# A top-k mixture of experts on eight cores: transposes one step earlier, and the output bias through a PSUM bank of its own

## The edit

The transposes of the next expert's tile 0 stand behind the last quarter of the first half, those of tiles 1 to 3 behind quarters 0 to 2 of the second. The eight b2 matmuls an expert are replaced by two into bank 4, before pieces 4 and 6 of stage 1. VectorE writes their product with the gate to outsb, and the evict of a tile multiplies by the gate and adds what stands there. The load of a b2 row waits for the b2 matmuls two experts earlier, instead of for that expert's last output.

```diff
@@ gpsimd, b2load(e)
                 if e >= 2:
-                    gpsimd.wait_ge(s_tffn, out_done(e - 2, 1, NS - 1))
+                    gpsimd.wait_ge(s_b2m, 2 * (e - 1))
@@ tensor
+            def t_b2(e, hh):
+                tensor.wait_ge(s_b2p[e % 2], 16 * (e // 2 + 1))
+                if hh == 0:
+                    tensor.wait_ge(s_idx, min(e + 2, E))
+                else:
+                    tensor.wait_ge(s_b2v, 2 * e + 1)
+                tensor.matmul(bank[4][:], ones_b[:], b2bf2[e % 2][0:1, 512 * hh:512 * (hh + 1)],
+                              start=True, stop=True).then_inc(s_b2m, 1)
+
@@ tensor, stage 1
                 for g8 in range(8):
                     if g8 == 2 and e + 1 < E:
                         t_dispatch(e + 1)
+                    if g8 == 4 or g8 == 6:
+                        t_b2(e, g8 // 2 - 2)
                     gi = e * NPC + g8
@@ tensor, between the stages
-                tensor.wait_ge(s_b2p[e % 2], 16 * (e // 2 + 1))
                 if e > 0:
                     tensor.wait_ge(s_vffn, VB)
@@ tensor, stage 2
                                 mm = tensor.matmul(PS4[sN][:],
                                                    h1T(8 * q + f)[:, 128 * sN:128 * (sN + 1)],
                                                    slot[gi % RING][:, f, :],
-                                                   start=(q == 0 and f == 0), stop=False)
+                                                   start=(q == 0 and f == 0),
+                                                   stop=(q == 3 and f == 7))
                             if q == 3:
-                                mm = tensor.matmul(PS4[sN][:], ones_b[:],
-                                                   b2bf2[e % 2][0:1, 512 * hh:512 * (hh + 1)],
-                                                   start=False, stop=True)
                                 mm.then_inc(s_tffn, 1)
                         if q < 3:
                             mm.then_inc(s_tffn, 1)
-                        if hh == 1 and e + 1 < E:
-                            t_exT(e + 1, q)
+                        if e + 1 < E and hh == 0 and q == 3:
+                            t_exT(e + 1, 0)
+                        if e + 1 < E and hh == 1 and q < 3:
+                            t_exT(e + 1, q + 1)
@@ vector, per expert
                 if e + 1 < E:
                     picks(e + 1)
                     slots_of(e + 1)
+                if e > 0:
+                    vector.wait_ge(s_gsc, 16 * NS * e)
+                else:
+                    vector.wait_ge(s_x1st, 16 * NG)
                 for hh in range(2):
+                    vector.wait_ge(s_b2m, 2 * e + hh + 1)
+                    for sN in range(NS):
+                        ins = vector.tensor_scalar(outsb[:, sN, 512 * hh:512 * (hh + 1)],
+                                                   bank[4][:], G2[e % 2][:, sN:sN + 1],
+                                                   None, ALU.mult)
+                    ins.then_inc(s_b2v, 1)
+                for hh in range(2):
+                    vector.wait_ge(s_b2v, 2 * e + hh + 1)
                     for i in range(NS):
                         sN = S_ORDER[hh][i]
-                        if hh == 0 and i == 0 and e > 0:
-                            vector.wait_ge(s_gsc, 16 * NS * e)
+                        hs = slice(512 * hh, 512 * (hh + 1))
                         vector.wait_ge(s_tffn, out_done(e, hh, i))
-                        vector.tensor_scalar(outsb[:, sN, 512 * hh:512 * (hh + 1)],
-                                             PS4[sN][:], G2[e % 2][:, sN:sN + 1],
-                                             None, ALU.mult).then_inc(s_vffn, 1)
+                        vector.scalar_tensor_tensor(outsb[:, sN, hs], PS4[sN][:],
+                                                    G2[e % 2][:, sN:sN + 1], outsb[:, sN, hs],
+                                                    ALU.mult, ALU.add).then_inc(s_vffn, 1)
```

More of the change, by code:

```diff
@@ L268, in build_program @@
         s_b2p = [sem("s_b2a"), sem("s_b2b")]
+        s_b2m = sem("s_b2m")
+        s_b2v = sem("s_b2v")
         s_tffn = sem("s_tffn")
```

## The computation

```python
x = layernorm(x + linear_attention(x))             # feature size 64, causal
logits = x @ Wg.T                                  # 8 experts
G, I = top_k(swapaxes(softmax(logits), 1, 2), 512) # each expert picks 512 tokens
ex  = take(x, I)                                   # (E, 512, 1024)
h1  = gelu(ex @ W1 + b1)                           # (E, 512, 4096)
out = G[..., None] * (h1 @ W2 + b2)                # (E, 512, 1024)
x = layernorm(x + zeros.at[I].add(out))
```

## Baseline

| | before |
|---|---|
| time, median of 3 (us) | 1223.47 |
| the profiled execution: its time / its span (us) | 1223.13 / 1221.6 |
| spans of the 8 cores (us) | 1211.6 to 1221.6 |
| mean granted clock, core 5 | 0.905 |
| PE busy (us, share) | 1023.5, 84% |
| ACT / DVE / POOL busy | 22% / 16% / 15% |
| DMA queue q0, share of 16 engines' span | 79.4% |
| chain that ended last | PE 81%, DVE 6%, DMA 4% |
| weight loads: number, size, time to landing | 128, 1024 KB, 31.4 us |

### One profiled run, no edit

How to read it: one execution, slowest core, us unless ns; L and a number is a source line. 1 busy time by engine, 2 the same in 40 slices (tenths; PEclk the granted TensorE clock), 3 DMA queues, 4 the chain that set the end, 5 groups by cost and what they waited for, 6 DMA issues and landing times.

```text
span 1221.6 us, 12638 instructions; the slowest of 8 cores (1211.6 to 1221.6 us)
## 1 busy us (share of the span) xinstructions
PE 1023.5 (84%) x4875; PEld 457.7 (37%) x4875; DVE 194.6 (16%) x565; ACT 272.4 (22%) x407; POOL 181.3 (15%) x225
## 2 busy tenths in 40 slices
PE   2767205999999999999999999999999999999600
PEld 0322102444444444444444444444444444444200
DVE  1455671000100010001000100100010000000043
ACT  0333103310241123013301330133013301330044
POOL 0013303200302030103200320032002200200200
PEclk9666557999999999999999999999999999999855
DMA  9677978999999999999999999999999999920289
GB/s 269 200 249 163 225 129 140 173 189 173 174 167 182 171 174 162 189 172 159 163 188 175 145 164 188 167 142 168 187 164 153 173 182 172 164 48 1 36 237 346
DMA packets 38521, 208.30 MB, mean 171 GB/s; under 512 B 4352, under 2 KB 4736, under 8 KB 21568
## 3 DMA queue, kind: packets, MB, share of 16 engines
q0 software_dynamic: 27968, 163.61, 79.4%
q1 hardware_dynamic: 9552, 42.73, 10.4%
q10 hardware_dynamic: 944, 1.17, 0.3%
HBM read 303.98 MB, written 37.75 MB: 280 GB/s over the span
## 4 chain that ended last, share of the span: by engine, by line
PE 81%; DVE 6%; DMA 4%; issue 3%; ACT 3%; POOL 1%; ACTq 1%; DVEq 0%; POOLq 0%; SPq 0%
PE bank L554 37%; PE bank L575 37%; DMA b1f<-b 2%; PE bank L580 2%; DVE sq_scr L733 2%; PE bank L531 1%; ACT ring L945 1%; DMA x1acc<-outsb,idx 1%; DMA ring<-x1acc 1%; ACT exT L916 1%; PE bank L424 1%; PE bank L407 1%; PE bank L486 1%; DVE ring L706 1%; PE bank L488 1%
## 5 line engine op out<-in xcount | busy, mean ns | idle before, releaser
L554 PE MATMUL bank<-exT,ring 128*128 128x512 bf16 x2048 | 454.7, 385 | 13.3 <-ACT exT L916 12.8
L575 PE MATMUL bank<-ring,big 128*128 128x512 bf16 x2048 | 456.5, 379 | 0.0
L554 PEld LDWEIGHTS bank<-exT,ring 128*128 128x128 bf16 x2048 | 201.7, 99 | 260.4 <-issue 28.5
L575 PEld LDWEIGHTS bank<-ring,big 128*128 128x128 bf16 x2048 | 194.8, 98 | 236.2 <-issue 12.7
L927 ACT ACTIVATE big<-bank,b1f 128x512 bf16<-128x512 f32 x256 | 175.9, 688 | 287.2 <-PE bank L554 287.2
L330 POOL DMA_DIRECT2D ring<-w x128 | 73.8, 587 | 470.0 <-PE bank L554 203.5
L821 DVE TENSOR_SCALAR outsb<-bank,G 128x512 f32<-128x512 f32 x64 | 48.0, 751 | 599.6 <-PE bank L580 599.6
L916 ACT ACTIVATE exT<-bank 128x1024 bf16<-128x1024 bf16 x32 | 32.5, 1024 | 455.5 <-PE bank L531 455.5
L354 POOL DMA_INDIRECT x1acc<-outsb,idx x32 | 50.7, 1583 | 107.8 <-DVE outsb L821 99.4
L338 POOL DMA_INDIRECT exg<-x1bf,idx x32 | 33.1, 1035 | 146.3 <-DVE idx L803 139.6
L802 DVE COPY dg<-bank 128x20 f32<-128x20 f32 x8 | 1.4, 179 | 293.3 <-DMA x1acc<-outsb,idx 264.1
(11 more groups left out here) (151 smaller groups left out, 316.5 us busy)
## 6 DMA issues: line engine op xcount, KB each, us to landing
ring<-w POOLq DMA_DIRECT2D x128, 1024.0 KB, 31.4
big<-xT SPq DMA_DIRECT2D x4, 2048.0 KB, 14.4
ring<-x1acc SPq DMA_DIRECT2D x16, 512.0 KB, 14.0
out<-ring SPq DMA_DIRECT2D x16, 512.0 KB, 16.9
ring<-x SPq DMA_DIRECT2D x3, 2048.0 KB, 20.4
x1acc<-ring SPq DMA_DIRECT2D x3, 2048.0 KB, 9.6
x1bf<-ring POOLq DMA_DIRECT2D x3, 1024.0 KB, 12.6
outsb<-x SPq DMA_DIRECT2D x1, 2048.0 KB, 29.3
```

Source lines behind the costliest of these rows:

```text
L554: mm = tensor.matmul(bank[kk % 2][:], slot[gi % RING][:, kt, 128 * jj:128 * (jj + 1)], exT2[e % 2][:, kt * KSEL:(kt + 1) * KSEL], start=(k ...
L575: mm = tensor.matmul(PS4[sN][:], h1T(8 * q + f)[:, 128 * sN:128 * (sN + 1)], slot[gi % RING][:, f, :], start=(q == 0 and f == 0), stop=False)
```

## A guess before measuring

TensorE was taken to bound the kernel, with DMA hardly less loaded: 1223.5 us, plus about 18 for the first stall, less 5 x 3.0 for experts 2 to 6, less 6 for the first and last two, about 1221 us (1208 to 1252).

## Timing with the edit

Slower: a run takes 1.2% more time than it did.

| | before | after |
|---|---|---|
| time, median (us) | 1224.72 | 1239.31 |
| ratio, 95% interval | | 1.0119, 1.0076 to 1.0162 |
| span of the profiled execution's slowest core (us) | 1221.6 (core 5) | 1237.4 (core 3) |
| spans of the 8 cores (us) | 1211.6 to 1221.6 | 1207.2 to 1237.4 |
| PE busy (us) | 1023.5 | 1001.1 |

The changed kernel is 1.2% slower. One of the four executions of the kernel before (1323.64 us) fell in a slower state of the chip, and so did one each of two kernels further down and of the kernel before that was timed beside them; this moves the medians given here by at most 1.3 us, and the ratios are taken without these executions. TensorE has 22 us less to do, and the slowest core ends 16 us later. The page after, of core 3: its head, the chain by line, and the groups that answer to those of before.

A forecast was written before the change was run, and what follows sets the result against it.

The forecast's parts named there:

- first stall: TensorE waits at expert 1's first b2 matmul for the scatters of the expert before; about 18 us in the sum.
- the first and the last experts: Term for what is saved in the first and the last two experts: 6 us less.
- the price of the later experts: After the first stall, 116.5 us an expert, DMA and TensorE nearly even; 5 x 3.0 us less for experts 2 to 6.
- The DMA work of 115 us: DMA engines' work an expert in the steady part, about 115 us from a busy share of 0.96.
- The saving: TensorE loses eight one-row matmuls against two new, and the last exT copy's wait: 3.4 us an expert, 26 in all.
- the big one: The 17 us stand at the first b2 matmul, expected not to come back at full size in later experts.
- the 1300 us of the other side: If scatter landings follow each expert's start, 17 us recur in experts 1 to 6: about 1300 us; slower by over 2% 0.21.
- The reason given: While TensorE stands at b2, the DMA queue works on, so the next scatter lands about one expert's DMA work later.
- the eight further VectorE instructions: Eight more VectorE instructions an expert, 0.75 us each, hit idle time and were given no price.

## Afterwards

### Why the prediction was wrong

The prediction was about 1221 us, a hair faster; the kernel takes 1239.31 us, 1.2% slower. Its sum was: 18 us for a first stall at the new b2 matmul, less 3 us in each of the five experts behind it, less 6 us for the first and the last experts.

**The main cause**, which the prediction named, is the wait of the first b2 matmul of an expert for the scatters of the expert before. In the changed kernel TensorE stands there for 53.5 us on the slowest core in six experts, and the matmuls behind the six waits take 13 us more than at full clock (96.2 us against 83.0 for six times 64). With the same two matmuls moved into stage 2, where the scatters have landed, the kernel took 1185.36 us: the wait costs 54 us by the medians, and without it the change would have brought 3%. With the matmuls left where they wait and only the scatters issued ahead of one weight load, it took 1209.4 us.

**The step that failed most is the price of the later experts.** After the first stall the prediction had 116.5 us an expert, "DMA and TensorE being nearly even", and so 15 us gained in five experts. On the slowest core it is 120.2 us (indices read from 369.9 to 971.0, five experts), which against the kernel before is 3.6 us lost instead of 15 gained; over the eight cores it is 116.4 to 120.2. The 120.2 us are 113.5 us of matmuls, a wait of 4.4 us on average, and 2.2 us of slow matmuls behind it, which had no term. The DMA work of 115 us had been worked out from a busy share, and the share does not give the pace: between 370 and 970 us it was 1.00 at 166 GB/s on the slowest core, with 120.2 us an expert, and 1.02 at 172 GB/s on the fastest, with 116.4. How much of the later waits is the queue's work and how much the chain from weight piece 0 through the scatters' issue to their landing stays open, and so does why the landings are further apart on one core than on another. On the fastest core these five experts did gain 15 us, but the metric takes the slowest.

**The first stall was taken too small**: 18 us, and beside it the 3 us saved in the first expert were counted as a gain. It had been read, rightly, as the distance from TensorE's old place to the landing (20 us in expert 1, of which 18 went into the sum). But a faster TensorE does not make the landing earlier: the indices behind the first landing, which the first wait is for, were read at 364.9 us before and 367.3 after, as means over the eight cores (single cores moved by up to 11 us either way). What TensorE saves ahead of such a wait comes back as a longer wait, 20.7 to 31.7 us, and slow matmuls follow. Counted from the first expert's dispatch, TensorE went on behind this wait 27.8 us later than it stood at that place before on the slowest core, and 17.5 us later on the fastest, where the prediction comes to about 15. The change with the b2 part alone shows the same from the other side: with the turn's wait of 1.6 us put back, the kernel took 1234.61 us, no more than with both parts of the change, while the transposes alone gave 1202.33 us.

**The saving was taken too small too**, which hid a part of this. The prediction had 3.4 us an expert, from eight small matmuls and the wait for the last exT copy. It is 6.0 us where the clock fell at the turn: 119.5 us from dispatch to dispatch before, 113.5 in the kernel with b2 in stage 2. The missing 2.6 us are mostly the slow matmuls behind the turn's wait (15.66 us for 64 against 13.81), which stood in the chain before and were not read; the rest is small, above all that a one-row matmul also lengthens the next eight from 1.73 to 1.83 us.

**The account on the slowest core** (core 3, against core 3 before). Waits of 53.5 us and slow matmuls of 13.2, less 42 saved (six turns of 6.0 us, the first of 4.1, since no slow matmuls stood behind it, and 2.4 in the last expert), are 24 us more; from TensorE's first dispatch to its last matmul it is 25.0. The span is only 18.3 us longer (1219.1 to 1237.4), because the part ahead of the experts took 2.6 us less in this execution and the part behind the last matmul 4.1 us less.

**What was right**: the mechanism of the wait, and that the big one would not come back. The later waits are 4.4 us on average, not 17, and the 1300 us of the other side did not happen. The reason given, a queue that works on while TensorE stands, holds too: the DMA share was 1.03 during the first wait, and the time from the last scatter's issue to the landing fell from 45.1 us in expert 1 to 17.7 in expert 3. Right also: that the evict with its addition and the eight further VectorE instructions an expert cost nothing (0.75 us each, and no TensorE wait leads to them), and that TensorE would wait for no weights.

### What to carry to other kernels

A small instruction put into the middle of a busy stage inherits all that its buffer waits for. Ask of every new wait when its releaser comes in the trace of the kernel before, and place the instruction behind that time: here the same two matmuls cost 54 us at one place and nearly nothing 35 us later (waits of 7 us in all on the slowest core, none on four of the eight). Time saved ahead of a wait on another queue is not saved: count either the wait from where the faster engine will stand and the saving, or the wait from where it stood and no saving. When two queues are nearly even in work per round, see which reaches the meeting point first after several rounds, not in one, and price the slowest core and not a typical one.

### What the runs showed of the hardware

- The same stop of 1.6 us does not always cost the same. In the kernel before, 39 of 56 such stops (seven on each of eight cores) were followed by 64 matmuls in 15.66 us instead of 13.97; in the kernel with the b2 part alone, none of 56 was. In the changed kernel 36 of 44 waits were followed by matmuls 1.4 to 2.9 us slower, little dependent on the length of the wait (1.8 to 31.7 us); the eight others, waits of 0.9 to 2.9 us, were followed by none. Why one stop has it and the next has not was not tried.
- The same four scatters of 512 KB took 45 us from the last issue to landing behind a full queue, and 16 to 20 us once the queue had run down. In the kernel with b2 in stage 2 a 1 MB weight load took 42.6 us to land, and TensorE waited for none.
- When TensorE waits on landings, the cores drift apart: spans of 1207.2 to 1237.4 us against 1211.6 to 1221.6 before, with first waits of 20.7 us on one core and 31.7 on another. In all four executions of the changed kernel, in each of the pairs 0 and 1, 2 and 3, 4 and 5, 6 and 7, one core ended 11 to 24 us after the other, and not the same one each time; in the executions of the kernel before it was 0 to 15 us, and 4 to 13 with b2 in stage 2. The metric takes the slowest. Why some cores' scatters land later was not tried.
